# Moving 256 columns of a VectorE product to GpSimd in a selective-scan network on eight cores

## The diff under test

GpSimd forms the first 256 columns of the odd pair's first C product, after its own two C products of the period and ahead of the two drives. VectorE forms the other 768 columns. The part of the C row that GpSimd needs is loaded into a buffer of its own, `share_row`, by two more DMAs per period; they stand in SyncE's order right after the load of the even pair's C row, and wait until GpSimd has formed the share before. TensorE waits for the share ahead of adding up the odd pair.

```diff
-SHARED_PAIRS = ()
+SHARE = 256
...
+        share_row = normed_mine[:, 0:SHARE]
...
+        share_in, share_multiplied = flag("share_in", PAIRS // 2 * 32), flag("share_multiplied", PAIRS // 2)
...
+                def load_share(j):
+
+                    pair, (kk, m) = t * PAIRS + j, divmod(j, MS)
+                    if pair > 1:
+                        sp.wait_ge(share_multiplied.sem, nth_pair(pair) - 1)
+                    for q, rows in enumerate((lower, upper)):
+                        row = bc_store[t, kk // 2, 2 * NS + NS * (kk % 2) + q * MS + m, 0:SHARE]
+                        sp.dma_start(share_row[rows], row.unsqueeze(0).broadcast_to([DH, SHARE])).then_inc(
+                            share_in.sem, 16)
...
                 for i in range(LOADS):
                     load_rows(i)
+                    if ROW_LOADS[i][0] == "C":
+                        load_share(ROW_LOADS[i][1] + 1)
...
+                def share_times_c(j):
+
+                    pair = t * PAIRS + j
+                    pool.wait_ge(share_in.sem, 32 * nth_pair(pair))
+                    pool.wait_ge(scanned.sem, 2 * pair + 1)
+                    first_columns = place(pair, 0)[:, 0:SHARE]
+                    nc.gpsimd.tensor_tensor(first_columns, first_columns, share_row, ALU.mult).then_inc(
+                        share_multiplied.sem, 1)
...
                     times_c(j)
+                    share_times_c(j + 1)
                     if j + 3 < PAIRS:
                         drive(j + 3, 0)
-                        if j + 1 in SHARED_PAIRS:
-                            half_times_c(j + 1)
                         drive(j + 3, 1)
...
-                    shares = j + 1 in SHARED_PAIRS
-                    times_c(first + j + 1, 0).then_inc(multiplied.sem, 2 if shares else 1)
-                    if j + 2 < PAIRS and not shares:
+                    times_c(first + j + 1, 0, slice(SHARE, None)).then_inc(multiplied.sem, 1)
+                    if j + 2 < PAIRS:
                         times_c(first + j + 1, 1).then_inc(multiplied.sem, 1)
...
-                    if j + 1 in SHARED_PAIRS:
-                        pe.wait_ge(shared_half.sem, nth_shared(t, j + 1))
+                    pe.wait_ge(share_multiplied.sem, nth_pair(pair + 1))
                     for h in range(2):
                         add_up(pair + 1, h)
...
+                pe.wait_ge(share_multiplied.sem, nth_pair(end - 1))
                 pe.wait_ge(last_half.sem, t + 1)
```

More of the change, by code:

```diff
@@ L63, in row_loads @@
             yield "B", j + 3
-        if j + 1 in SHARED_PAIRS:
-            yield "C", j + 1
 ROW_LOADS = tuple(row_loads())
@@ L349, in program @@
         pool_multiplied = flag("pool_multiplied", PAIRS // 2)
-        shared_half = flag("shared_half", len(SHARED_PAIRS))
+        share_in, share_multiplied = flag("share_in", PAIRS // 2 * 32), flag("share_multiplied", PAIRS // 2)
         exp_out, scanned, summed = (flag(n, UNITS) for n in ("exp_out", "scanned", "summed"))
@@ L377, in used @@
                 return drive_out.sem, nth_unit(2 * pair + 1)
-            if j in SHARED_PAIRS:
-                return shared_half.sem, nth_shared(t, j)
             return pool_multiplied.sem, nth_pair(pair)
-        def nth_shared(t, j):
-            return shared_half.at(t, SHARED_PAIRS.index(j) + 1)
         y_out = flag("y_out", 3)
```

## What the kernel has to compute

```python
def _selective_scan(u, delta, A, Bm, Cm, D):
    def step(h, inp):
        ut, dt, bt, ct = inp
        dA = jnp.exp(dt[..., None] * A)
        h = dA * h + dt[..., None] * bt[:, :, None, :] * ut[..., None]
        y = jnp.sum(h * ct[:, :, None, :], axis=-1)
        return (h, y)
    h0 = jnp.zeros((Bb, Kk, Di, N), u.dtype)
    _, ys = lax.scan(step, h0, (u_t, d_t, B_t, C_t))
    return jnp.moveaxis(ys, 0, -1) + D[None, :, :, None] * u
```

## Where the time went without the edit

| | |
|---|---|
| time, median of 3 (lowest to highest) | 665.51 us (664.69 to 667.04) |
| profiled execution: slowest core, span | 664.6 us (cores 659.7 to 664.6) |
| TensorE busy | 559.7 us, 84% |
| VectorE busy | 537.2 us, 81% |
| ScalarE busy | 489.9 us, 74% |
| GpSimd busy | 374.5 us, 56% |
| idle of VectorE ahead of the scans into `prod` from P_m, and into `state` from P_m | 6.8 us and 5.3 us |
| idle of GpSimd ahead of the drives `nrm`, slots in `spare` and in `fourth` | 5.5 us and 4.5 us, for the transfer `soft<-soft` |
| step rows of the fourth direction, layer 0: issue to SyncE's queue; ScalarE's decay of the upper half starts | 153.78 us; 170.91 us |

### Its profile

The page is one execution under the profiler, slowest core; times in us unless marked ns, Lnnn a source line. Parts: engine busy times, 40 slices in busy tenths (PEclk is TensorE's granted clock), DMA queues, the critical chain, the costliest instruction groups (busy, mean ns, idle before and its releaser), DMA issues.

```text
span 664.6 us, 7610 instructions; the slowest of 8 cores (659.7 to 664.6 us)
## 1 busy us (share of the span) xinstructions
PE 559.7 (84%) x2621; PEld 285.4 (43%) x2621; DVE 537.2 (81%) x568; ACT 489.9 (74%) x873; POOL 374.5 (56%) x186
## 2 busy tenths in 40 slices
PE   8989898879888887878676887898899998888986
PEld 3633434334323243434342533333598643433463
DVE  3689999999999477899999999955542754889755
ACT  5988878978983488797978798531366654999962
POOL 3799879699986068998988988803053000000000
PEclk9978787877897998798889789799889898999999
DMA  7168877956540006474472653000000230000000
GB/s 232 26 142 182 172 152 172 198 143 166 144 98 0 1 0 144 108 180 124 112 178 76 162 125 107 20 0 1 0 1 1 28 134 0 1 1 1 1 1 9
DMA packets 18007, 55.50 MB, mean 84 GB/s; under 512 B 3208, under 2 KB 5896, under 8 KB 17840
## 3 DMA queue, kind: packets, MB, share of 16 engines
q1 hardware_dynamic: 17968, 55.01, 34.7%
HBM read 44.35 MB, written 1.21 MB: 69 GB/s over the span
## 4 chain that ended last, share of the span: by engine, by line
PE 28%; ACT 24%; DVE 8%; issue 2%; POOL 1%; DVEq 0%; ACTq 0%
ACT fourth L788 8%; PE P_y L1462 4%; PE P_b L1578 3%; DVE prod L1138 3%; PE P_m L1578 3%; PE P_y L1826 2%; ACT P_b L811 2%; ACT P_m L811 2%; ACT delta L1009 2%; ACT soft L1009 2%; ACT spare L1009 2%; ACT fourth L1009 2%; PE P_b L1854 1%; PE P_m L1817 1%; PE P_c L1854 1%
## 5 line engine op out<-in xcount | busy, mean ns | idle before, releaser
L788 ACT ACTIVATE fourth<-padded,b_turned 128x128 f32<-128x128 f32 x464 | 143.0, 388 | 9.5 <-PE P_b L1578 9.4
L609 POOL TENSOR_TENSOR prod<-prod,spare 128x1024 f32<-128x1024 f32 x44 | 103.1, 2362 | 15.2 <-DVE prod L1138 15.2
L1462 PE MATMUL P_y<-state,shared_weights 128*64 128x512 f32 x288 | 82.1, 694 | 7.7 <-DVE state L1147 6.7
L1578 PE MATMUL P_m<-shared_weights,fourth 128*128 128x128 f32 x256 | 43.0, 322 | 49.3 <-ACT fourth L788 49.2
L1138 DVE TENSOR_TENSOR_SCAN prod<-spare,P_m 128x1024 f32<-128x1024 f32 x32 | 72.9, 2280 | 6.8 <-PE P_m L1578 3.2
L1138 DVE TENSOR_TENSOR_SCAN state<-P_m,fourth 128x1024 f32<-128x1024 f32 x32 | 72.6, 2270 | 5.3 <-PE P_y L1462 2.1
L1147 DVE TENSOR_TENSOR state<-state,P_c 128x1024 f32<-128x1024 f32 (+1 forms) x66 | 74.6, 1172 | 1.0 <-PE P_c L1462 1.0
L1462 PE MATMUL P_y<-prod,shared_weights 128*64 128x512 f32 x288 | 75.1, 642 | 0.0
L1138 DVE TENSOR_TENSOR_SCAN prod<-spare,P_b 128x1024 f32<-128x1024 f32 x32 | 72.3, 2259 | 0.0
L1138 DVE TENSOR_TENSOR_SCAN state<-P_b,nrm 128x1024 f32<-128x1024 f32 x30 | 68.0, 2268 | 0.8 <-issue 0.8
L1578 PEld LDWEIGHTS P_m<-shared_weights,fourth 128*128 128x128 f32 x256 | 33.9, 162 | 79.1 <-ACT fourth L788 73.0
(11 more groups left out here) (344 smaller groups left out, 1113.9 us busy)
## 6 DMA issues: line engine op xcount, KB each, us to landing
spare<-bc_store SPq DMA_DIRECT2D x86, 256.0 KB, 4.4
fourth<-bc_store SPq DMA_DIRECT2D x42, 256.0 KB, 4.4
soft<-soft SPq DMA_DIRECT2D x18, 256.0 KB, 5.3
shared_weights<-in_shared_w SPq DMA_DIRECT2D x15, 239.5 KB, 6.5
lqhk<-delta SPq DMA_DIRECT2D x12, 256.0 KB, 5.4
delta<-gate_store SPq DMA_DIRECT2D x4, 512.0 KB, 8.0
delta<-delta SPq DMA_DIRECT2D x6, 256.0 KB, 6.1
delta<-in_pick_w SPq DMA_DIRECT2D x1, 1024.0 KB, 10.5
```

The lines of the kernel that those rows point to most:

```text
L609: last = nc.gpsimd.tensor_tensor(place(pair, dh), place(pair, dh), slots[load % 3], ALU.mult)
L788: last = nc.scalar.activation(to, du, ACT.Identity, scale=b_turned[:, kk // 2, n:n + 1])
L1462: return nc.tensor.matmul(out[:, part], lhsT, rhs[:, part], start=start, stop=stop)
L1578: last = nc.tensor.transpose((P_m, P_b)[dh][:, b * 128:b * 128 + 128], turned_drive[:, dh, b * 128:b * 128 + 128], sw("ident"))
```

## Timing with the edit

Slower: a run takes 3.8% more time than it did.

| | before | after |
|---|---|---|
| time, median | 665.1 us (664.34 to 667.04) | 691.72 us (689.69 to 693.75) |
| ratio to before, 95% interval | | 1.0376 (1.0343 to 1.0409) |
| profiled execution: span of the slowest core | 664.6 us | 687.9 us |
| VectorE's idle time ahead of its scans | 12.9 us | 42.4 us |
| GpSimd busy | 374.5 us | 395.9 us |

The account below looks back on a forecast made before the run. VectorE was taken to set the selective scan's pace; stalls of 6 to 7 us a layer against 4.3 gained lose about 4 us over both layers, giving 669 us, range 658 to 676.

Parts of the forecast that it names:

- VectorE saves 0.27 us a period: Selective scan: 256 columns fewer in one VectorE product cut its period from 10.98 to 10.71 us.
- GpSimd's 0.72 us fits into its period: Selective scan: the added GpSimd product brings its large products from about 9.4 to 10.1 us in a 10.7 us period.
- GpSimd idles 2.8 to 3.6 us at each change of direction for the upper step x u rows: GpSimd's second drive waits for rows issued only after its share, three times a layer.
- VectorE stalls 6 to 7 us a layer, for the most part because GpSimd's drives come late: Selective scan: GpSimd's lag beyond its about 5 us of lead stalls VectorE, against 4.3 us gained a layer.
- The decays were to come 2 us late: New directions: upper steps following the delayed step spread may reach ScalarE's decays 2 us late.
- 8 forecast: SyncE's queue at a new direction: the step spread slips behind the share load's wait by some 8 us.
- The upper step x u rows were named first as the carrier of the loss: SyncE's queue, once per new direction: their spread waits behind the share load, so GpSimd idles 2.8 to 3.6 us.
- The other side, a gain to 659 us: Transfers land in 3 to 4 us, GpSimd's lag stays inside its lead, most of 8.5 us kept; chance of faster 0.30.
- the 8.5: VectorE's saving in us over 16 periods in each of two layers, giving 657 us if nothing else bound.

Follow-up runs that it names:

- the five variants: Changed kernel: second buffer 663.38 us, step rows ahead 683.28, upper step x u rows ahead 683.05, all but those ahead 685.49; kernel before: wait alone 684.97.

## Afterwards

### Why the prediction had the direction right and the size wrong

The prediction was 669 us, about 4 us slower; the kernel took 691.72 against 665.1 us.

**The main cause** is one wait in SyncE's order. The share has one buffer, so its load waits until GpSimd has formed the share before, and the transfers that spread the step and step x u rows of a new direction stand behind that load. Against the same period before, the step rows leave 8.9 to 12.7 us later, and the upper step rows, which wait for them, 5.4 to 9.6 us later. ScalarE's decays and GpSimd's drives start late, and VectorE stalls at each of the six changes of direction. Shown from both sides: with a second buffer for the share, all work and loads in place, the kernel took 663.38 us; the kernel before with only such a wait added took 684.97 us. The direction was forecast from this wait, so it was not luck; the path from the wait to VectorE was another than the one that was priced.

**VectorE saves 0.27 us a period: right.** The product of 768 columns took 0.930 us against 1.204, and VectorE's period away from the changes of direction went from 10.98 to 10.71 us.

**GpSimd's 0.72 us fits into its period: right.** It took 0.729 us, and with the second buffer the periods of 10.71 us hold beside it.

**GpSimd idles 2.8 to 3.6 us at each change of direction for the upper step x u rows: right for the drive that it named.** GpSimd waited 19.3 us for them in six times, 3.2 us each. Another 15.9 us ahead of the first drive of the period were not counted.

**VectorE stalls 6 to 7 us a layer, for the most part because GpSimd's drives come late: wrong, and the step that failed.** VectorE's idle time ahead of its scans grew by 29.5 us, 14.8 us a layer. It waited 24.9 us for ScalarE's decays, and only 5.4 us for GpSimd's drives. Three terms were too small or absent:

- The decays were to come 2 us late, as something that might happen. ScalarE waited 3.3 to 7.9 us for the upper step rows, 5.0 on average, at all six changes. The estimate was made at one change, the fourth direction of layer 0, which is the one where the rows slipped least: the step rows slipped by 8.9 us there (8 forecast) and the upper ones by 5.4, at the others by 9.8 to 12.7 and 6.8 to 9.6. The upper step rows were issued late and hardly slower: from issue to landing they took 6.8 us against 6.1 before (medians of six).
- The lower step x u rows stand behind the same load and were not counted. GpSimd's first drive of a new direction waits for them; with the wait alone added to the kernel before, that is 19.9 us in four times.
- The layer's last scan was not looked at. GpSimd, late, is still at work beside it, and it grew from 2.70 us to 5.05 and 4.49 us, 4.1 us in both layers together.

**The upper step x u rows were named first as the carrier of the loss: only in part right.** With these rows issued ahead of the share load, and the step rows still behind it, the kernel took 683.05 us, and VectorE still waited 25.9 us for the decays. With three share loads of a layer put behind the chain of the step rows, so that only the upper step x u rows still wait behind a share load, it took 685.49 us, and VectorE waited 10.9 us for GpSimd's drives; but there GpSimd also waited 5.4 us in layer 0 for share rows that the move made late. So either part alone keeps most of the loss, and the two do not add. That the two waits hide each other, as they lie in the same stretch after a change of direction, is a reading of these two runs and not shown by itself. In layer 1, where neither that price nor the weights disturb, the step rows' chain was the larger part: freeing it gave back 4.5 of 8.9 us as the mean of the cores, freeing the upper step x u rows 1.0.

**The other side, a gain to 659 us: it did not come even without the wait.** With the second buffer the gain was 2 us of the 8.5. In its profile the idle time ahead of the scans is 19.5 us against 12.9, and the last scan of layer 0 took 4.56 us: 6.6 and 1.9 us, which is the saving over again. Layer 1 alone gained, 179.0 against 181.0 us as the mean of the cores; layer 0 lost about as much, 183.3 against 181.5, and what gain there is lies outside of the scans. That the added idle time comes of the 2.1 MB of share rows beside the weights in layer 0 is not shown; no run took the loads away alone.

### What to carry to other kernels

When a DMA is added to an engine's issue order, list what stands behind it there, and compare the moment at which its wait ends with the moments at which those are issued now; a wait that costs the new transfer nothing can hold back all that stand behind it. Follow a delayed transfer to the end of its chain of dependent transfers, not to its first user. Price the delay at every place where it occurs, and not at one. And where two late arrivals meet in one stretch, expect little from mending only one.

### What the runs showed of the hardware

Here a VectorE scan whose two inputs both lie in SBUF made no headway beside a GpSimd product. Only the last scan of a layer has its decay in `spare` and its drive in `nrm`; the others have one input in PSUM and take 2.26 to 2.28 us beside GpSimd's products. After the change GpSimd is late at the end of layer 0, and its last products and its share lie across this scan:

```profile
225.47 4.67 POOL L615 TENSOR_TENSOR prod<-prod,spare 128x1024 f32<-128x1024 f32 x2
227.91 5.05 DVE L1143 TENSOR_TENSOR_SCAN state<-spare,nrm 128x1024 f32<-128x1024 f32 x1
230.09 0.72 POOL L606 TENSOR_TENSOR state<-state,normed_mine 128x256 f32<-128x256 f32 x1
```

The scan began at 227.91 us, but ended 2.15 us after the share, whose end is at 230.81. In the kernel before it is the same, with the products alone:

```profile
207.07 4.69 POOL L609 TENSOR_TENSOR prod<-prod,spare 128x1024 f32<-128x1024 f32 x2 [1.65 <-DVE prod L1138]
211.21 2.70 DVE L1138 TENSOR_TENSOR_SCAN state<-spare,nrm 128x1024 f32<-128x1024 f32 x1
```

The products end at 211.76 us, and the scan 2.15 us later. In the profiles of the two kernels and the five variants, on all eight cores and in both layers, this scan ended 2.14 to 2.16 us after the last GpSimd product that ended before it. By this reading its 2.70 us held some 0.54 us of waiting even before the change, and after it the scan only waited longer. With the second buffer GpSimd was in time at the end of layer 1, and there it was the share that waited:

```profile
428.72 2.70 DVE L1146 TENSOR_TENSOR_SCAN state<-spare,nrm 128x1024 f32<-128x1024 f32 x1
429.24 2.71 POOL L609 TENSOR_TENSOR state<-state,normed_mine 128x256 f32<-128x256 f32 x1
```

256 columns took 2.71 us in place of 0.73, and ended 0.53 us after the scan. The Trainium skill, "SBUF — State Buffer", section "SBUF: two separate sides", says that VectorE and GpSimd contend for one pair of ports, that a VectorE operation with two SBUF inputs is among those that take it, and that whoever comes second is blocked for the whole instruction. The traces agree on the blocking: 5.05 against 2.70 us for the scan, 2.71 against 0.73 us for the share. On the order they agree only in part: in layer 0 after the change the share began 2.18 us after the scan by the trace, and still went ahead of it.
